# Decoder layer on one core: context keys, weight rounding and self-attention in one stage of 32 steps

### What is the reference?

```python
# self-attention, 16 heads of 32, two softmaxes per head
attn1 = softmax(q1 @ k1.T / sqrt(32)); attn2 = softmax(q2 @ k2.T / sqrt(32))
x = layernorm(x + ((attn1 - lam * attn2) @ v) @ o_w.T)
# cross-attention: what depends on the context and the weights only
kv_c = kv @ W_kvc                      # 8 x 375 rows, 512 -> 128
k_rope = rope(kv_c @ W_kr)             # 64 columns more
# scores use (q_c @ W_uq) . (kv_c @ W_uk); the output uses kv_c @ W_uv @ W_o
# FFN: every row of w_gate, w_up (1408 x 512) and w_down (512 x 1408)
w_scale = max(abs(W), axis=1) / 448
qw = fp8(W / w_scale)
```

### Which lines change?

The first two blocks become one block of 32 steps, two batches at a time: step s is head group (s mod 8)//2 of one batch of the pair. Projections are made for both batches of a pair at once (224 columns) and only for one head group ahead; heads of one step are projected two steps before. Each step also has one item in front (values of a batch, the join of a batch's heads, or a part of a batch's keys), one of 34 weight pieces (at most 512 columns, all rounded here), and in some steps products of the query weights or of the value weights. All of these but the scores share two PSUM banks in a fixed order. Keys have 192 columns, not 256: the product with the swapped rotary weights is gone, and GpSimd rotates the stored rows. The probabilities have one buffer instead of two. The buffers of the gathered rows hold the contexts until the last keys are made, so that GpSimd's gathers stand at the end of the block.

```diff
-                           ctx_t[half][:, c, k * KROWS:(k + 1) * KROWS], wkvx[:, c, :],   # 256 columns, first block
...
+            V, PAIRS = NPROJ - 1, B // 2
+            PER_PAIR = 2 * NJ
+            STEPS = PAIRS * PER_PAIR
...
+            ctx_t = [rows_kv[k][:].rearrange("p t n -> p (t n)")[:, 0:DC * LK].rearrange("p (c n) -> p c n", c=DC)
+                     for k in range(2)]
...
-            prob = [sb(f"prob{k}", [T, HG, 2, T]) for k in range(2)]
+            prob = sb("prob", [T, HG, 2, T])
...
+            def in_front(s):
+                pair, i = divmod(s, PER_PAIR)
+                if i < 2:
+                    return "V", (2 * pair + i,)
+                if pair > 0 and i < 4:
+                    return "J", (2 * pair - 4 + i,)
+                k = i - 2 if pair == 0 else 4 * pair + i - 2
+                if k < 2 * B:
+                    return "K", (k // 2, k % 2)
+                return ("M", ()) if k == 2 * B else None
+            def piece_at(s):
+                return s + 2
+            def joined_at(s):
+                return range(s - 2, s - 1) if 2 <= s < 2 + NH // 2 else range(0)
+            VALUES_AT = {28: (0, 2), 29: (2, 4), 30: (4, 8), 31: (8, 12)}
...
             @block.gpsimd
             def _(pool):
...
+                def rotate(b):
+                    who, value = drains_until(place["K", (b, 1)])
+                    pool.wait_ge(drain_act, value)
+                    if b > 0:
+                        pool.wait_ge(keys_rot, b)
+                    k = key_rows[b % 2][:, :, KVC:KW].rearrange("p t (s r) -> p t s r", s=2)
+                    pool.tensor_tensor(rot[:, :, 0, :], k[:, :, 1, :], rope_k[:, :, 1, 0, :], ALU.mult)
+                    count(pool.tensor_tensor(rot[:, :, 1, :], k[:, :, 0, :], rope_k[:, :, 1, 1, :], ALU.mult))
+                    count(pool.tensor_tensor(k, k, rope_k[:, :, 0], ALU.mult))
+                    pool.tensor_tensor(k, k, rot, ALU.add).then_inc(keys_rot, 1)
...
+                pool.wait_ge(idx_set, 1)
+                for half in range(2):
+                    pool.wait_ge(table_out[half], 8 * B)
+                pool.wait_ge(mean_stored, 16 * B)
+                pool.wait_ge(fill, filled("K", B - 1, 1))
                 for b in range(2):
                     gather_keys(pool, b)
                     rotate_keys(pool, b)
 
             @block.tensor
             def _(pe):
...
+                    for i in range(2):
                         for c in range(DC):
+                            mm = pe.matmul(r[:, i * 2 * T:(i + 1) * 2 * T], wqk[:, j, 2 * e + i, c, :],
+                                           x_t[pair % 2][:, c, :], start=(c == 0), stop=(c == DC - 1))
...
+                    for i, k in enumerate((0, 1) if part == 0 else (2,)):
+                        for c in range(DC):
+                            mm = pe.matmul(r[0:KROWS, i * KW:(i + 1) * KW], ctx_t[half][:, c, k * KROWS:(k + 1) * KROWS],
+                                           wkvx[:, c, :], start=(c == 0), stop=(c == DC - 1))
...
+                for s in range(STEPS):
+                    scores(s)
+                    front = in_front(s)
...
+                    if s > 0:
+                        turn(s - 1)
+                    if s <= LAST_P:
+                        project(s)
+                    if s > 0:
+                        heads_out(s - 1)
+                    piece(piece_at(s))
+                    for k in joined_at(s):
+                        join_queries(k)
+                    for h in values_at(s):
                         join_values(h)
...
             @block.scalar
             def _(act):
...
+                for s in range(STEPS):
+                    exp(s)
...
+                    if s > 0:
+                        store_att(s - 1)
+                    if s + 1 < STEPS:
+                        pieces.scale(act, piece_at(s + 1))
+                    if s <= LAST_P:
+                        store_chunks(s)
+                    if s > 0:
+                        store_heads(s - 1)
+                    store_piece(piece_at(s))
...
             @block.vector
             def _(dve):
...
+                for s in range(STEPS):
+                    top(s)
+                    round_piece(piece_at(s))
...
+                    if s + 1 < STEPS:
+                        pieces.inverse(dve, piece_at(s + 1))
+                    combine(s)
```

More of the change, by code:

```diff
@@ L94 @@
 class Pieces:
[L101 to L118, removed]
@@ L137, in scale, with __init__ @@
[L137 to L151, removed]
+    def __init__(self, sb, sem, chain, ident, identb, per_max):
+        self.chain, self.ident, self.identb, self.per_max = chain, ident, identb, per_max
+        self.units = [[(u, m, m * D, D) for m in range(2)] for u in range(FC)] \
+            + [[(u, k, at, n) for k, (at, n) in enumerate(FCH)] for u in range(FC, FC + DC)]
+        self.pieces = [piece for unit in self.units for piece in unit]
+        self.raw = [sb(f"raw{k}", [P, F]) for k in range(2)]
+        self.mag = sb("mag", [P, D])
+        self.summ = sb("summ", [P, D])
+        self.qt = [sb(f"qt{k}", [P, D], BF16) for k in range(2)]
+        self.amax = sb("amax", [P, 1])
+        self.wsc = [sb(f"wsc{k}", [P, 2]) for k in range(4)]
+        self.inv = [sb(f"inv{k}", [P, 2]) for k in range(4)]
+        self.raw_in = [sem(f"raw_in{k}") for k in range(2)]
+        self.inv_set = sem("inv_set")
+        self.scaled = sem("scaled")
+        self.quant = sem("quant")
@@ new lines, in first, with landed, slot, inverses @@
+    def first(self, u):
+        return sum(len(unit) for unit in self.units[:u])
+    def landed(self, u):
+        return sum(32 if v < FC else 16 for v in range(u % 2, u + 1, 2))
+    def slot(self, p):
+        u, m, _, _ = self.pieces[p]
+        return (p if u < FC else self.first(u)) % 4
+    def inverses(self, p):
+        return sum(u < FC or m == 0 for u, m, _, _ in self.pieces[:p + 1])
+    def load(self, pool, u, order, a):
+        if u >= 2:
+            pool.wait_ge(self.scaled, self.first(u - 1))
+        raw, landed = self.raw[u % 2], self.raw_in[u % 2]
+        if u < FC:
+            for m, name in enumerate(("w_gate", "w_up")):
+                pool.indirect_dma_start(raw[:, m * D:(m + 1) * D], None, a[name],
+                                        bass.IndirectOffsetOnAxis(order[:, u:u + 1], 0)).then_inc(landed, 16)
+        else:
+            pool.dma_start(raw[:], a["w_down"][u - FC]).then_inc(landed, 16)
@@ L161, in transpose @@
+    def transpose(self, pe, p, bank):
+        u, m, _, width = self.pieces[p]
+        pe.wait_ge(self.quant, p + 1)
         for h in range(width // P):
[L162 to L173, removed]
+            mm = pe.transpose(bank.bitcast(BF16)[:, h * P:(h + 1) * P], self.qt[p % 2][:, h * P:(h + 1) * P],
+                              self.identb[:])
+        if u < FC or m == 0:
+            mm = pe.matmul(bank[0:T, 512 - P:512], self.wsc[self.slot(p)][:, 0:1].broadcast_to([P, T]), self.ident[:],
+                           start=True, stop=True)
+        return mm
@@ L277, in normalise_x @@
                 chain(last)
[L281 to L295 removed]
+        w_in = keep("w_in", [P, NPROJ * DC * D])
+        wqk = w_in[:, 0:4 * DC * D].rearrange("p (j m c n) -> p j m c n", j=NJ, m=4, c=DC)
+        w_v = w_in[:, 4 * DC * D:NPROJ * DC * D].rearrange("p (c n) -> p c n", c=DC)
+        wvo = w_in[:, 0:4 * DC * D].rearrange("p (h n) -> p h n", h=NH)
+        early = w_in[:, 4 * DC * D:NPROJ * DC * D]
+        wuv_t = early.rearrange("p (h n) -> p h n", h=NH)
         with ExitStack() as st:
@@ L337, in build @@
[L337 to L350, removed]
@@ L414, in _ @@
-            @block.gpsimd
-            def _(pool):
-                pool.memset(ones[:], 1.0).then_inc(ones_set, 1)
-                pool.dma_start(order[:], a["order"]).then_inc(ord_in, 16)
-                pool.wait_ge(ord_in, 16)
-                pieces.gather(pool, order, order_c[0], 0, 0, GU, a)
-                pool.dma_start(pieces.raw[DOWN][:], a["w_down"][0]).then_inc(pieces.raw_in[DOWN], 16)
-                with pool.Fori(1, EARLY) as i:
-                    pool.wait_ge(pieces.scaled, 4 * i - 2)
-                    pool.sem_inc(pieces.gathers, 1)
-                    pieces.gather(pool, order, order_c[0], i, i, GU, a)
-                    pool.wait_ge(pieces.scaled, 4 * i)
-                    pool.sem_inc(pieces.gathers, 1)
-                    pool.dma_start(pieces.raw[DOWN][:], a["w_down"][i]).then_inc(pieces.raw_in[DOWN], 16)
@@ new lines, in build @@
+            down_flat = down_w[:].bitcast(F32).rearrange("p c n -> p (c n)")
+            wuk_t = down_flat[:, 0:NH * KVC].rearrange("p (h n) -> p h n", h=NH)
+            UQ_FIRST = 12
+            x_flat = x_full[:].rearrange("p b d -> p (b d)")
+            wuq_lo = x_flat[:, 0:UQ_FIRST * QC]
+            spare = x_flat[:, UQ_FIRST * QC:]
+            wkvc_t, wkr = spare[:, 0:D], spare[:, D:D + ROPE]
```

(218 more changed lines are left out.)

790 lines of the change are left out of this document (304 added, 486 removed).

### Where does the old version spend its time?

The page is one execution under the profiler, slowest core; times in us unless marked ns, Lnnn a source line. Parts: engine busy times, 40 slices in busy tenths (PEclk is TensorE's granted clock), DMA queues, the critical chain, the costliest instruction groups (busy, mean ns, idle before and its releaser), DMA issues.

```text
span 748.5 us, 13356 instructions
## 1 busy us (share of the span) xinstructions
PE 674.2 (90%) x5184; PEld 497.9 (67%) x5184; DVE 532.0 (71%) x891; ACT 355.5 (47%) x754; POOL 174.3 (23%) x157
## 2 busy tenths in 40 slices
PE   6898789999999999887999899999999999996953
PEld 5676687877877877633885767757586775754421
DVE  1788506889889889883266469597886969866574
ACT  2465615655665665654250534426273352725233
POOL 2120020100101473000006143453424445020110
PEclk9999899999999999999999999999999999998985
DMA  6888380101101210601001010101001010000000
GB/s 208 301 293 298 121 268 13 42 1 42 42 2 40 62 42 23 241 41 43 2 1 43 11 32 2 43 0 46 11 19 38 1 55 1 14 0 14 0 13 25
DMA packets 16998, 46.65 MB, mean 62 GB/s; under 512 B 3078, under 2 KB 9139, under 8 KB 15795
## 3 DMA queue, kind: packets, MB, share of 16 engines
q1 hardware_dynamic: 11506, 30.99, 11.8%
q0 software_dynamic: 5440, 14.95, 6.7%
HBM read 41.79 MB, written 4.15 MB: 61 GB/s over the span
## 4 chain that ended last, share of the span: by engine, by line
PE 37%; DVE 7%; ACT 6%; issue 1%; DMA 1%; POOL 0%; DVEq 0%
PE ring L1275 13%; PE ring L1206 6%; PE ring L1293 4%; PE ring L1212 3%; PE s_ps L1242 3%; PE s_ps L1237 2%; PE ring L1194 2%; PE ring L1309 1%; ACT k_r L1391 1%; ACT hq_t L1451 1%; PE ring L1265 1%; DVE w_in L86 1%; DVE hq L91 1%; ACT mask L1416 1%; PE ring L1228 1%
## 5 line engine op out<-in xcount | busy, mean ns | idle before, releaser
L709 PEld LDWEIGHTS proj_ps<-x_t,w_in 128*128 128x128 f32 x1024 | 119.3, 194 | 8.8 <-issue 8.6
L709 PE MATMUL proj_ps<-x_t,w_in 128*128 128x112 f32 x1024 | 120.7, 277 | 2.0 <-PEq L298 2.0
L1275 PE MATMUL ring<-w_in,oc_t 128*112 128x512 f32 x256 | 111.2, 592 | 0.0
L233 POOL DMA_INDIRECT rows_kv<-key_table,row_idx x64 | 65.1, 1017 | 129.4 <-PE ring L1265 111.9
L1275 PEld LDWEIGHTS ring<-w_in,oc_t 128*112 128x112 f32 x256 | 45.1, 177 | 60.7 <-issue 60.5
L870 ACT ACTIVATE prob<-score_ps,smax 112x112 f32<-112x112 f32 x256 | 66.2, 371 | 27.6 <-DVE smax L958 26.5
L958 DVE TENSOR_REDUCE smax<-score_ps 112x8 f32<-112x896 f32 x32 | 34.8, 1088 | 44.2 <-PE score_ps L724 44.0
L1153 POOL TENSOR_TENSOR w_in<-w_in,up 112x1024 f32<-112x1024 f32 (+1 forms) x14 | 29.0, 2090 | 108.3 <-ACT w_in L1426 108.3
L122 POOL COPY order_c<-order 128x1 int32 (+1 forms) x11 | 3.4, 305 | 197.5 <-ACT gu_summ L144 133.9
L523 PE MATMUL key_ps<-wkvx,ctx_uq 128*125 128x256 f32 x192 | 47.0, 406 | 0.7 <-ACT wkvx L436 0.7
L860 ACT ACTIVATE qk<-proj_ps 128x448 f32<-128x448 f32 x32 | 17.8, 555 | 56.0 <-PE proj_ps L709 56.0
(11 more groups left out here) (196 smaller groups left out, 1385.3 us busy)
## 6 DMA issues: line engine op xcount, KB each, us to landing
ctx_uq<-in_ctx_t SPq DMA_DIRECT2D x8, 750.0 KB, 7.8
w_in<-in_w_in SPq DMA_DIRECT2D x5, 1024.0 KB, 11.2
w_in<-in_w_o SPq DMA_DIRECT2D x1, 4096.0 KB, 14.1
raw<-in_w_down POOLq DMA_DIRECT2D x4, 704.0 KB, 8.6
key_table<-key_rows SPq DMA_DIRECT2D x8, 281.2 KB
x_t<-in_x_t SPq DMA_DIRECT2D x8, 224.0 KB, 3.8
x_all<-in_x SPq DMA_DIRECT2D x1, 1792.0 KB, 9.4
out<-x_all SPq DMA_DIRECT2D x8, 224.0 KB, 2.2
```

The source lines that it names most:

```text
L233: pool.indirect_dma_start(rows_kv[half][:, t, :], None, table[:], bass.IndirectOffsetOnAxis(row_idx[:, b * NT + t:b * NT + t + 1], 0))\
L709: mm = pe.matmul(proj_ps[:, bank, j * T:(j + 1) * T], w_in[:, m, c, j * P:(j + 1) * P], x_t[half][:, c, :], start=(c == 0), stop=(c == DC ...
L1275: mm = pe.matmul(r[0:T, :], oc_t[:, h].rearrange("p g q -> p (g q)"), wvo[:, h, :], start=(h == 0), stop=(h == NH - 1))
```

### How fast was the old version?

| what | value |
|---|---|
| median of 3 executions (all: 747.66, 748.89, 745.0) | 747.66 us |
| the profiled execution's own time | 751.05 us |
| its span | 748.5 us |
| TensorE, VectorE, ScalarE, GpSimd busy | 674.2, 532.0, 355.5, 174.3 us |
| first block (about 0 to 114 us): TensorE busy in 0:30, 30:60, 60:90, 90:114 | 22.12, 26.23, 25.25, 20.42 us |
| second block (about 114 to 351 us): TensorE busy in 114:150, 150:200, 200:250, 250:300, 300:350 | 35.03, 49.75, 49.57, 49.75, 42.07 us |
| granted TensorE clock in 30:60, 60:90, 90:114, 150:300, 300:350 | 0.94, 0.89, 0.93, 1.00, 0.93 |
| VectorE for one head group: maximum, sum, product, difference | 1.09, 1.08, 1.09, 0.64 us |
| VectorE for one piece of 512: absolute maximum, then three rounding operations | 0.68, 0.43, 0.69, 0.69 us |
| ScalarE for one piece of 512: two scalings, store of weights, store of scales | 0.74, 0.74, 0.6, 0.3 us |
| ScalarE for one store of 128x448 | 0.55 us |
| TensorE, 8 matmuls with 512 columns | 3.66 us |

### What was predicted before the run?

TensorE was taken to bound both old blocks, with GpSimd's gathers setting the merged block's end near 338 us. That is 13 us earlier than before; with the third block unchanged this gives 735 us, range 718 to 752 us.

### What happened to the run time?

Change in run time: -1.6%.

| | before | after |
|---|---|---|
| median of 4 executions | 748.27 us | 735.9 us (734.87 to 736.61) |
| span of the profiled execution | 748.5 us | 733.1 us |
| end of the work that the change touches | 351.5 us | 331.1 us |
| the last block, which is the same in both | 397.0 us | 402.0 us |

The ratio is 0.984, with a 95% interval from 0.9811 to 0.9869: 12.4 us less. The spans differ by more, 15.4 us, because the profiled execution of the kernel before took 751.05 us, 2.8 us above the median; where the text splits a gain by stages, it goes by the spans.

What follows compares the result with a forecast made beforehand.

Steps and rivals of the forecast that it cites:

- mean step: The 32 steps of the merged block: 9.1 us each on average, though short steps take about 8 us.
- step 30 starts: Near the merged block's end: step 30 starts near 295 us and stores the last mean.
- two gathers and rotations: GpSimd at the merged block's end: the same work that took 35 us before, now from near 303 to 338 us.
- every engine starts the last block: End of the merged block: every engine waits for GpSimd's gathers, which end near 338 us.
- TensorE's work, forecast at 285 us: Merged block: of about 321 us, projections save 18, keys 14 and the mean's matmuls 3 us; about 285 us stay.
- A saving of 18 us: Projections: 512 matmuls of 224 columns at about 196 ns each, instead of 1024 narrow ones, save 18 us.
- The mean's matmuls: TensorE's matmuls for the mean in the merged block: 3 us saved.
- GpSimd sets the block's end: Merged block's end: TensorE is through near 325 us, but gathers released by the last mean run to near 338 us.
- The start: Before step 0: some 12 us idle until weights and the first two pieces are there; step 0 begins near 21 us.
- The floor of 7.9 us for a step: Each step: maximum, exponentials, sum, product and difference follow one another through one buffer, 1.1 + 3.0 + 3.3 us with handovers.
- feared loss of 0.7 us a step: Steps: VectorE and ScalarE over 85% full, two shared banks in fixed order; 755 us; chance of slower by over 0.5%: 0.14.
- The third is unchanged: The last block, after the merged one: it takes as long as before, which gives 735 us in total.

### Why the prediction of 735 us was right, and which of its steps were off

The kernel took 735.9 us, 12.4 us less than before. The main cause of the gain is that TensorE bounds the 32 steps (it idled 10.4 us of 272) and has less to do in them: the keys have fewer columns, and the projections stream the same columns in half as many matmuls and weight loads. The projections fell from 120.7 to 104.2 us (512 matmul instructions of 224 columns instead of 1024 of 112), the keys from 47.0 to 35.4 us (192 columns instead of 256). With the projections split into 112 columns again and nothing else altered, the kernel took 747.0 us, 0.9992 of the kernel before (0.9964 to 1.0021): as slow as before the change. With keys of 256 columns alone it took 741.5 us. Undone like this, the two groups cost 18.1 and 10.3 us more, and the steps grew by 11.4 and 10.1 us. By the medians the two are worth 11.1 and 5.6 us, together more than the 12.4 us gained; what takes a part back is the pause at the block's end, treated below. Neither both undone at once nor either of them in the two blocks kept apart was run, so what the merging alone is worth is not shown.

The Trainium skill, page "TensorE: Matmul & The Clock Gate", section "LDWEIGHTS (loading the stationary operand)", says that a weight load costs by its own columns P, and not by the contraction dimension, P / 1.2 ns, which for 128 columns is 107 ns. The traces fit that in part: 1024 such loads were busy for 119.3 us before, 117 ns each, but the 512 loads of the kernel after were busy for 95.6 us, 187 ns each, with the same mean duration (194 and 192 ns). Loads overlap each other and the matmuls, so no trace here gives the cost of a load by itself. What they do give is 118 ns for each matmul instruction with 112 moving columns and 204 ns for each with 224, instead of 236 for two; how much of these 32 ns is the load that is saved stays open.

| step of the prediction | predicted | measured |
|---|---|---|
| TensorE work up to the block's end | 285 us | 291.8 us |
| step 0 starts | 21 us | 25.0 us |
| mean step | 9.1 us | 8.74 us |
| step 30 starts | 295 us | 287.3 us |
| TensorE through | 325 us | 320.5 us |
| GpSimd starts gathering | 303 us | 294.5 us |
| two gathers and rotations | 35 us | 32.7 us |
| every engine starts the last block | 338 us | 331.1 us |
| last block | unchanged, 397 us | 402.0 us |

**TensorE's work, forecast at 285 us: 7 us too low.** A saving of 18 us was forecast for the projections from 196 ns for an instruction with 224 columns. A straight line between the 118 ns at 112 columns and the 245 ns at 256, the forecast's own figures, gives 217 ns, and 196 ns would have saved 20 us; 204 ns and 16.5 us were measured. For the keys 14 us were forecast, where the same line gives 11 us; 11.6 us were measured. The mean's matmuls saved 2.6 us of 3 (9.1 to 6.5 us). The products with 512 columns, taken as unchanged, cost 7.5 us more (74.8 to 82.3 us), eight of them 5.9 us at the start of the first step, where the granted clock was 0.61, instead of 3.7 us later; smaller groups made up for a part of it.

**GpSimd sets the block's end: right.** It was forecast that the last mean, stored in step 30, releases 35 us of gathers that outlast TensorE. With the second batch's gather moved into the last block, the time fell to 728.1 us (ratio 0.9739), and TensorE's wait from 10.6 to 3.3 us.

**The start: 4 us too early.** TensorE's list puts the first two weight pieces ahead of the first scores, and they come one after the other through one scaling buffer. TensorE waited 4.9 us for the first rounding and 2.3 us for the second:

```profile
20.67 0.58 PE L172 MATMUL proj_ps<-identb,qt 128*128 128x128 bf16 x4 [4.89 <-DVE qt L89]
...
24.01 0.58 PE L172 MATMUL proj_ps<-identb,qt 128*128 128x128 bf16 x4 [2.26 <-DVE qt L89]
...
25.03 1.10 PE L621 MATMUL score_ps<-qk 32*112 32x112 f32 x16
```

**The floor of 7.9 us for a step: wrong.** It was built from 3.0 us for eight exponentials, 8 times the 371 ns that the row calls the mean of one. Neighbouring activations overlap; the row's busy time over its count is 66.2/256 = 259 ns, 2.07 us for eight, and the timeline shows just that. ScalarE, forecast to be as full, was busy 181.4 of 273 us, 5.8 us a step. So a step with one key tile in front lasts not 8 us but what TensorE needs for it: 6.3 us, from the scores at 213.80 us to the next at 220.08 us. TensorE's timeline, and one step's exponentials in ScalarE's:

```profile
213.80 0.66 PE L621 MATMUL score_ps<-qk 32*112 32x112 f32 x16
...
220.08 0.66 PE L621 MATMUL score_ps<-qk 32*112 32x112 f32 x16
```
```profile
215.66 2.07 ACT L796 ACTIVATE prob<-score_ps,smax 112x112 f32<-112x112 f32 x8 [0.98 <-DVE smax L885]
```

The one buffer for probabilities can therefore have cost little: TensorE idled 10.4 us in 272 us of steps, for whatever reason (a kernel with two buffers was not run). The feared loss of 0.7 us a step, which would have given 755 us, didn't come.

**"The third is unchanged", said of the last block: wrong by 5 us, and it hid the other error.** The last block's instructions are the same, but it took 402.0 instead of 397.0 us. TensorE had stood still for 10.6 us, and the granted clock was 0.50, the lower of its two levels, to 340 us, so that 16 matmuls took 3.75 instead of 2.04 us. The Trainium skill, page "TensorE: Matmul & The Clock Gate", section "What's actually happening", says that the throttled state is the default and that activity releases it. The runs agree. Shortening the wait to 3.3 us or 1.2 us didn't keep the clock; closing it to 0.3 us with useless matmuls did, twice, with a granted clock of 1.00 and 2.04 us for the same 16 matmuls. On top of the moved gather, four such matmuls (3.6 us of extra work) brought 728.1 to 724.1 us. They recover 3 of the 5 us, by the first masking, which came 22.6 instead of 25.6 us after the start of the last block (22.0 us before the change). The rest shows between 380 and 422 us of the kernel after: 41.9 us from the second masking to the third instead of 40.2, with a granted clock of 0.83 from 410 to 420 us instead of 1.00. All six variants of the changed kernel that were run have that loss too (41.7 to 43.1 us), whether the clock was kept at the block's start or not; why the clock falls there and not in the kernel before was not tried.

So the cause and the direction were forecast rightly, but that the total came out within 1 us is luck: the block ended 7 us earlier than forecast, and the last block gave 5 us back. (The forecast added up windows of a trace; the sum to hold against it is the span of 733.1 us, of an execution that took 734.9 us.)

### What carries over to other kernels?

Where TensorE bounds a loop, look for narrow matmuls that load the same weights and can be joined (here two of 112 columns into one of 224), and for columns that another engine can make; merging the stages filled no idle time on balance here. When a merge frees a buffer late, follow the engine that waits for it to the end of the block, since every engine waits there, and price the pause twice: its length, and the lower clock behind it. Multiply by busy time over count, not by the mean of one, when operations follow each other on one engine.

### What did the runs show of the hardware that was not expected?

- Between GpSimd's last rotation and the next block lie 3.85 us in all four profiles in which GpSimd came last (the kernel after, narrow projections, wide keys, 11 extra matmuls), to the hundredth. Before the change GpSimd had been done 61 us earlier. Where ScalarE came last, before the change, the next block followed its last activation by 0.3 us, and where TensorE came last, with the wait closed, its last matmul by 0.3 us. What the 3.85 us are is open.
- A wait of TensorE of 1.2 us, with a short load and another wait of 0.6 us behind it, was followed by a granted clock of 0.50; a wait of 0.95 us at the same place in the kernel before was not. The same work with a wait of 0.3 us kept 1.00 in both runs, although TensorE waited another 1.5 us for weights from 326.0 and 336.0 us on, behind the 16 matmuls. So the length of one wait doesn't tell by itself whether the clock falls.
- Adding work to TensorE made the kernel faster: four useless matmuls at the end of the block brought the median from 728.1 to 724.1 us.
